# A transformer layer on 8 cores: VectorE and ScalarE instructions put in another order at the borders between stages

### Which function is being tuned?

```python
x = L0_attn_t                                   # (16, 4096, 1024) f32, two sequences a core
n = layernorm(x)
qkv = n @ W_qkv.T + b_qkv
attn = softmax(Q @ K.T / sqrt(1024))            # 4096 x 4096 for each sequence
x = x + layernorm(attn @ V)
y = layernorm(x)
h = silu(y @ wg.T) * (y @ wu.T)                 # hidden 3072, weights int / 127
x = x + layernorm(h @ wd.T)
```

### What was edited?

In the first sequence the layernorm of the last tile (j = 7) of blocks 0 to 2 leaves the block's end: its statistics go into the third score iteration of the next block (i = 2) and its scaling into the fourth (i = 3), on both engines behind what these iterations have. That of block 3, with the statistics of the second layernorm of sequence 0's last tile, goes behind the first two value tiles of sequence 1. At the feed-forward beginning ScalarE copies the partial results of row 1 ahead of the last layernorm's scale. At each change of groups the three parts of output tile 8g+4 and the input sums are interleaved, and the third sum goes behind `dve_zb`. At the end the parts of the last two output tiles are interleaved. The stores follow the new order. No work is added or removed.

```diff
--- before.py
+++ after.py
@@ -1226,6 +1226,10 @@
             if i == 1 and b > 0:
                 act_ry(e, s * NT + 8 * b - 1)
             act_e11(e, n)
+            if s == 0 and b > 0 and i == 2:
+                act_rs_x(e, NT + 8 * b - 1)
+            elif s == 0 and b > 0 and i == 3:
+                act_norm_x(e, NT + 8 * b - 1)
             if i + 1 < NP:
                 act_s5(e, n + 1)
         n = n0 + NP - 1
@@ -1236,11 +1240,14 @@
             here = j < 7 or (s == 0 and b == 3)
             if here:
                 act_rz(e, s * NT + 8 * b + j)
-            if s == 0:
+            if s == 0 and j < 7:
                 act_rs_x(e, NT + 8 * b + j)
                 act_norm_x(e, NT + 8 * b + j)
             if here:
                 act_ry(e, s * NT + 8 * b + j)
+        if s == 0 and b == 3:
+            act_rs_x(e, 2 * NT - 1)
+            act_norm_x(e, 2 * NT - 1)
 
     def act_silu_a(e, g, r):
         e.wait_ge(p2_mm, fn(g, r) + 1)
@@ -1267,10 +1274,12 @@
         act_s5(e, fn(0, 0), 0, 0)
         act_y(e, fn(0, 0), 0, 0)
         act_rz(e, NSEQ * NT - 1)
+        act_s5(e, fn(0, 1), 0, 1)
+        act_y(e, fn(0, 1), 0, 1)
         act_ry(e, NSEQ * NT - 1)
         for g in range(NCG):
             for r in range(NH):
-                if g + r > 0:
+                if g > 0 or r > 1:
                     act_y(e, fn(g, r), g, r)
                 if r > 0:
                     act_silu_b(e, g, r - 1)
@@ -1278,7 +1287,7 @@
                     act_rd(e, 8 * g - 2)
                     act_rd(e, 8 * g - 1)
                 act_silu_a(e, g, r)
-                if r + 1 < NH:
+                if r + 1 < NH and g + r > 0:
                     act_s5(e, fn(g, r + 1), g, r + 1)
             act_y(e, fn(g, 24), g, 24)
             act_silu_b(e, g, 23)
@@ -1354,6 +1363,7 @@
         if o == 0 and s > 0:
             for i in range(3):
                 e.wait_ge(z_st[i], 16 * ((s * NT - i + 2) // 3))
+            e.wait_ge(x2_set, s * NT)
         if o >= 2:
             e.wait_ge(stat_mm, m - 1)
         sq, bt = accs[o % 2], accb[o % 2]
@@ -1534,6 +1544,10 @@
                 dve_den(e, n - 1, 1)
             if i == 1 and b > 0:
                 dve_y(e, zt)
+            if s == 0 and b > 0 and i == 2:
+                dve_stat_x(e, NT + 8 * b - 1)
+            elif s == 0 and b > 0 and i == 3:
+                dve_nmr_x(e, NT + 8 * b - 1)
         dve_den(e, n0 + NP - 1, 0)
         dve_den(e, n0 + NP - 1, 1)
         for j in range(8):
@@ -1541,19 +1555,19 @@
             here = j < 7 or (s == 0 and b == 3)
             if here:
                 dve_z_stat(e, n)
-            if s == 0:
+            if s == 0 and j < 7:
                 dve_stat_x(e, NT + 8 * b + j)
-            elif j < 6:
+            elif s == 1 and j < 6:
                 dve_wprep1(e, 6 * b + j, j % 3)
             if here:
                 dve_z_sum(e, n)
-            if s == 0:
+            if s == 0 and j < 7:
                 dve_nmr_x(e, NT + 8 * b + j)
-            if here:
+            if here and 8 * b + j < 31:
                 dve_y_stat(e, n)
             if s == 1 and j < 6:
                 dve_wprep2(e, 6 * b + j, j % 3)
-            if here:
+            if here and 8 * b + j < 31:
                 dve_y(e, n)
             if b < 3 and 2 <= j < 6:
                 dve_tq(e, s * NB + b + 1, j - 2, s, b)
@@ -1603,6 +1617,11 @@
                 if s > 0 and o < 7:
                     for j in range(4):
                         dve_values(e, s, o, j)
+                        if s == 1 and o == 0 and j == 1:
+                            dve_y_stat(e, NT - 1)
+                            dve_stat_x(e, 2 * NT - 1)
+                            dve_y(e, NT - 1)
+                            dve_nmr_x(e, 2 * NT - 1)
                 dve_keys(e, s, o)
             k = s * NB
             dve_values(e, s, 7, 0)
@@ -1782,25 +1801,34 @@
                 if r < 27:
                     dve_ds1(e, g, r - 23, 0, 12)
                     dve_ds3(e, g, r - 23, 0, 12)
-                elif g + 1 < NCG:
+                if r == 27 and g + 1 < NCG:
+                    dve_out_stat(e, 8 * g + 4)
                     e.wait_ge(x2_ld, 16 * (g + 2))
                     e.wait_ge(p5_mm, fn(g, 26) + 1)
                     dve_tx1(e, g + 1)
+                    dve_out_sum(e, 8 * g + 4)
                     dve_tx3(e, g + 1)
-                    e.wait_ge(p6_mm, fn(g, 26) + 1)
-                    dve_tx2(e, g + 1)
-                dve_out(e, 8 * g + 2 * (r - 25))
+                    dve_out_end(e, 8 * g + 4)
+                else:
+                    dve_out(e, 8 * g + 2 * (r - 25))
                 dve_zb(e, fn(g, r))
                 if r < 27:
                     dve_ds2(e, g, r - 23)
                     dve_ds4(e, g, r - 23)
+                elif g + 1 < NCG:
+                    e.wait_ge(p6_mm, fn(g, 26) + 1)
+                    dve_tx2(e, g + 1)
                 dve_out(e, 8 * g + 2 * (r - 25) + 1)
                 dve_wb(e, fn(g, r), g, r)
                 if r == 27 and g + 1 < NCG:
                     e.wait_ge(p3_mm, fn(g, 26) + 1)
                     dve_tx4(e, g + 1)
-        dve_out(e, 62)
-        dve_out(e, 63)
+        dve_out_stat(e, 62)
+        dve_out_sum(e, 62)
+        dve_out_stat(e, 63)
+        dve_out_end(e, 62)
+        dve_out_sum(e, 63)
+        dve_out_end(e, 63)
 
 
 
@@ -1873,12 +1901,12 @@
                         pool_wprep(e, b, j)
                 for j in range(8):
                     n = s * NT + 8 * b + j
-                    if s == 0 and j == 7 and b < 3:
-                        pool_store_x1(e, 8 * b + j)
                     pool_store_z(e, n)
-                    if s == 0 and (j < 7 or b == 3):
+                    if s == 0 and j < 7:
                         pool_store_x1(e, 8 * b + j)
                     pool_store_x2(e, n)
+                    if s == 0 and j == 7:
+                        pool_store_x1(e, 8 * b + j)
                     if s == 1 and j + 3 < 6:
                         pool_wprep(e, b, j + 3)
         e.wait_ge(wd_ld, 16 * NH)
```

### Where does the old version spend its time?

The page is one execution under the profiler, slowest core; times in us unless marked ns, Lnnn a source line. Parts: engine busy times, 40 slices in busy tenths (PEclk is TensorE's granted clock), DMA queues, the critical chain, the costliest instruction groups (busy, mean ns, idle before and its releaser), DMA issues.

```text
span 4032.7 us, 60527 instructions; the slowest of 8 cores (4024.1 to 4032.7 us)
## 1 busy us (share of the span) xinstructions
PE 3938.9 (98%) x18634; PEld 1801.4 (45%) x18634; DVE 2177.2 (54%) x3468; ACT 1389.3 (34%) x2505; POOL 234.2 (6%) x339
## 2 busy tenths in 40 slices
PE   7899999999999999999999999999999999999998
PEld 3444444444444444444444444444444444444443
DVE  5376555655555655555555445464645455464645
ACT  5465243433323350505141232323232323323231
POOL 0000000000010001010101040000000000000000
PEclk9899999999999999999999999999999999999999
DMA  8645454454546657475656654455353645454551
GB/s 208 184 185 169 150 173 155 159 157 151 162 150 143 154 144 206 143 190 168 164 187 165 211 156 162 132 149 169 118 178 108 189 114 182 121 176 127 168 148 68
DMA packets 302578, 639.39 MB, mean 159 GB/s; under 512 B 143296, under 2 KB 161728, under 8 KB 298176
## 3 DMA queue, kind: packets, MB, share of 16 engines
q1 hardware_dynamic: 256112, 476.12, 40.9%
q0 software_dynamic: 46160, 159.40, 12.6%
HBM read 472.92 MB, written 162.53 MB: 158 GB/s over the span
## 4 chain that ended last, share of the span: by engine, by line
PE 94%; DVE 2%; DMA 2%; issue 1%; ACT 1%; DVEq 0%; ACTq 0%; SPq 0%; POOL 0%; POOLq 0%
PE xw L862 22%; PE pvk L656 5%; PE pvk L629 5%; PE xw L932 4%; PE yv L913 4%; PE xw L878 4%; PE yv L894 4%; PE xw L903 4%; PE xw L922 4%; PE yv L886 4%; PE xw L765 3%; PE yv L755 3%; PE xw L738 3%; PE xw L800 3%; PE xw L789 3%; PE yv L780 3%
## 5 line engine op out<-in xcount | busy, mean ns | idle before, releaser
L862 PE MATMUL xw<-v,p 128*128 128x512 bf16 x4096 | 891.2, 379 | 0.0
L862 PEld LDWEIGHTS xw<-v,p 128*128 128x128 bf16 x4096 | 400.9, 98 | 481.3
L1434 DVE TENSOR_TENSOR xw<-xw,s 128x512 f32<-128x512 f32 x352 | 246.1, 699 | 430.9 <-PE xw L932 315.2
L1108 ACT ACTIVATE yv<-xw 128x512 f32<-128x512 f32 x352 | 204.9, 582 | 528.8 <-PE xw L878 228.6
L1428 DVE TENSOR_TENSOR yv<-xw,s 128x512 f32<-128x512 f32 x352 | 244.4, 694 | 234.1 <-PE xw L789 198.8
L1649 DVE SCALAR_TENSOR_TENSOR hact<-xw,silu 128x512 bf16<-128x512 f32 x192 | 132.8, 692 | 323.7 <-ACT silu L1257 323.6
L1451 DVE TENSOR_TENSOR acc<-acc,p 128x1024 f32<-128x1024 f32 x248 | 301.6, 1216 | 10.7 <-ACT p L1119 6.1
L1100 ACT ACTIVATE s<-yv 128x512 f32<-128x512 f32 x352 | 210.1, 597 | 184.8 <-PE yv L990 81.4
L1251 ACT ACTIVATE silu<-yv 128x512 bf16<-128x512 f32 x192 | 114.7, 597 | 368.0 <-PE yv L886 368.0
L629 PE MATMUL pvk<-wv,xq 128*128 128x512 bf16 x1024 | 232.9, 385 | 3.0 <-DVE v L1328 3.0
L656 PE MATMUL pvk<-xq,mt 128*128 128x512 bf16 x960 | 210.7, 379 | 1.1 <-ACT mt L1192 1.1
(11 more groups left out here) (186 smaller groups left out, 5362.2 us busy)
## 6 DMA issues: line engine op xcount, KB each, us to landing
ring<-wc_d SPq DMA_DIRECT2D x192, 512.0 KB, 4.5
ring<-wc_d SPq DMA_DIRECT2D x192, 384.0 KB, 3.6
ring<-kc_d SPq DMA_DIRECT2D x128, 512.0 KB, 4.8
ring<-kc_d SPq DMA_DIRECT2D x128, 384.0 KB, 3.5
tt<-t SPq DMA_DIRECT2D x64, 512.0 KB, 5.1
z_d<-tt POOLq DMA_DIRECT2D x64, 512.0 KB, 3.6
tt<-z_d SPq DMA_DIRECT2D x64, 512.0 KB, 4.4
out<-tt POOLq DMA_DIRECT2D x64, 512.0 KB, 3.2
```

Source lines behind the costliest of these rows:

```text
L862: ins = e.matmul(out=xw[j % 2][:, hf * 512:(hf + 1) * 512], lhsT=p[:, ti * 1024 + j * 128:ti * 1024 + (j + 1) * 128], rhs=v[:, ti * 1024 + ...
L1434: e.tensor_tensor(out=pw[i], in0=px[i], in1=s5[i][:], op=ALU.add).then_inc(wb_set, 1)
```

### How fast was the old version?

| of the span of core 5 | before |
|---|---|
| TensorE busy | 3938.9 us, 98% |
| VectorE busy | 2177.2 us, 54% |
| ScalarE busy | 1389.3 us, 34% |
| TensorE waits before L629 for VectorE's `v` (L1328), once, at 1181 us | 3.0 us |
| TensorE waits before L922 for ScalarE's `yv` (L1108), longest, at 2261 us | 3.4 us |
| TensorE waits before L789 for ScalarE's `yv` (L1108), longest, at 962 us | 2.1 us |
| TensorE waits before L913 for VectorE's `tt` (L1725), 7 times | 10.6 us in all |
| last matmul group begins (L979) | 4011.96 us |

### What did the forecast say?

The prediction took TensorE, 98% busy, to bound the kernel. From 4031.2 us it took 14 us of gains and added 27 us for three blocks and 9 us for group changes: 4053 us, range 4036 to 4067 us.

### Faster or slower?

The kernel needs nearly the same time, 0.48% more.

The kernel after takes 4051.16 us (median of five, 4050.58 to 4051.88) against 4031.2 us. The ratio is 1.0048 with a 95% interval of 1.0036 to 1.006: 20 us slower, clear of noise and far inside 2%. The prediction said 4053 us. Some executions of any of these kernels are disturbed: the clock of a whole die is lower in them; they are left out of every ratio here, every profiled execution is undisturbed, and with the blocks put back (the first experiment) it is the only undisturbed one of four, so that no ratio is given there.

What follows compares the result with a forecast made beforehand.

Steps and rivals of the forecast that it cites:

- Step 1: Sequence 0, third and fourth score iterations: ScalarE's copies come late behind scale and scaling, TensorE waits 3.1 and 2.4 us.
- Step 2: Same score iterations: each wait also costs clock, 1.5 to 2 us more, so 9 us per block, 27 us in all.
- Step 3: Seven feed-forward group changes: late statistics and two input sums delay the second tile's sum, 1.2 us each, 9 us lost.
- Step 4: Waits at the stage borders and the last two output tiles: the moves and interleaving win together 14 us.
- Change of sequences: TensorE's wait of 3.0 us at 1181 us, with half clock behind it, goes wholly: about 5 us won.
- Feed-forward beginning: At 2261 us some 4 of 7 us are won, since first silu copies and VectorE's adds still come late.
- The wait at 962 us: TensorE's wait of 2.1 us at a block's end, with half clock behind it, goes wholly: about 4 us won.
- End: Last two output tiles: interleaving their parts gives 1 us.
- The rival: ScalarE's and VectorE's slack absorbs the moved tile, group changes keep their time, only gains remain: 4017 us, about 1 in 8.

Runs made afterwards that it cites:

- the first experiment: Against the kernel after, the last tile's layernorm of blocks 0 to 2 goes back to the block's end; 4028.62 us in the profiled execution, no ratio.

### Why was the prediction right in sum, and where its terms were off?

**The main cause.** The change put two ScalarE parts of the next sequence's layernorm, a scale of 0.5 us and a scaling of 1.24 us, into two score iterations, each in front of the copies that TensorE's next product group needs, and each waiting for a VectorE result that comes late in the same iteration. ScalarE keeps program order, so the copies waited too: TensorE stood 2.9 and 2.1 us in each of three blocks of the first sequence, and after most of these waits it ran at half clock for some microseconds. Together that is 7 to 8 us a block and 23 us in all. With this part alone put back the kernel took 4028.6 us against 4050.6 us; with the same work left in the score iterations but each part one iteration behind the one that it waits for, it took 4027.6 us. So the cost was the waiting, not the work. Beside it the changes of feed-forward groups cost 6.1 us, and the other parts of the change won 8.4 us, which leaves the 20 us.

**Step 1, the wait in program order.** The prediction followed the new chain through one iteration: accumulation, statistics, scale, two copies, and compared its end with the time at which the product group had been ready. It said 3.1 and 2.4 us; 2.9 and 2.1 us were measured. The Trainium skill states the rule behind it (PSUM — Partial Sum Buffer, "Engine vs sequencer instructions": the queues of ScalarE and VectorE are strictly first in, first out); this trace agrees, with ScalarE idle for 4.54 us in front of a 0.29 us instruction while a copy with ready input stood behind it.

**Step 2, the clock.** It added 1.5 to 2 us to each wait. The three blocks took 23.5 us more than with each part an iteration behind its input (+23.0 against -0.5 us), which is 7.8 us a block; less 5.0 us of waits, 2.8 us are left, 1.4 us for each wait where 1.5 to 2 us were said. One reason is that the clock did not fall after every wait: on the slowest core it fell after five of six, and over 776 to 784 us, around the wait of 2.88 us in the second of the three blocks, the granted clock stayed at 1.00, where it was 0.79 over 555 to 563 us, around the same wait in the first. Over 550 to 575 us the mean granted clock was 0.86, where the kernel with the blocks put back has 1.00. After the wait of 2.88 us the weight loads came 0.43 us apart (559.52, 559.95, 560.38) in place of 0.22 us, which is half of the full clock. The Trainium skill (TensorE: Matmul & The Clock Gate, Part 1: The HAM clock gate) names two states, 1.2 and 2.4 GHz, and the trace agrees: 0.43 and 0.22 us are a ratio of two.

**Step 3, the changes of feed-forward groups.** It said that the first output tile's late statistics and two input sums of 1.2 us behind them make the second tile's sum late, at 1.2 us a change and 9 us in all. The mechanism was right, and with the third input sum alone moved from in front of the second tile to behind it the loss vanished (6.1 us to 0.2 us). The size was off by a third: 0.85 us a change. The tile's sum began 0.2 us after TensorE's weight loads of L1008 began before the change (2467.26 and 2467.03) and 2.2 us after with it (2481.29 and 2479.09), so it came 2.0 us later where the prediction had it 2.6 us later, from 2468.5 to 2471.1.

**Step 4, the gains, said to be 14 us.** This term was too large; about 8.4 us were found on the median core.
- Change of sequences: 5 us said, 4.2 us measured. TensorE's wait of 3.0 us is gone, and the clock stays at 1.00. Core by core it is 4.6 to 4.8 us on seven cores and 2.9 us on core 4, whose clock had stayed at 1.00 there before the change too.
- Feed-forward beginning: 4 us said, 2.8 us measured. The wait of 3.4 us is replaced by two of 1.1 us, for the first silu copy and for VectorE's add behind it, both foreseen.
- The wait at 962 us, at the end of a block: 4 us said, next to nothing found on six of eight cores. This is the step that failed: it priced the wait from the slowest core's trace, with the lowered clock behind it, and it set the waits of the new order at nothing. All eight cores have the wait, 1.1 to 2.2 us there and 0.8 to 1.7 us at the two block ends before, since at each of them VectorE waits 2.5 to 3.8 us for the tile's load. What only the slowest core, core 5, had is the lowered clock; core 3 waited 2.2 us too and kept the full clock. Both as the trace of the kernel before has them, core 3 first:

```profile
953.45 0.69 DVE L1310 BATCH_NORM_STATS2 st_a<-xr 128x6 f32<-128x512 f32 x1 [3.81 <-DMA xr<-t]
...
958.74 1.02 PE L789 MATMUL xw<-tq,ring 128*128 128x512 bf16 x4 [2.21 <-ACT yv L1108]
```
```profile
961.98 1.02 PE L789 MATMUL xw<-tq,ring 128*128 128x512 bf16 x4 [2.15 <-ACT yv L1108]
```

  And the windows of 950 to 980 us, with the granted clock third from the end (1.00 on core 3, 0.94 on core 5):

```profile
950.00:980.00 30.00, 27.79 (x129) 12.26 (x127) 17.06 (x27) 15.28 (x29) 2.16 (x4) 1.00 0.50 159
```
```profile
950.00:980.00 30.00, 27.85 (x122) 12.13 (x121) 15.84 (x28) 13.76 (x26) 3.23 (x6) 0.94 0.48 151
```

  With the tile moved and each of its parts an iteration behind its input, the block's wait for the load is gone, and the block took 2.6 us less than before on core 5, 1.1 us less on core 3 and 0.0 to 0.6 us less on the other six. A wait of 0.7 us for VectorE's output sum, which this order has at each block's end, takes part of it back; where some 0.4 us more went stays open. So the load's wait belongs to the order, but it was worth little without the lowered clock.
- End: 1 us said, 1.0 us measured behind the last matmul group, and 0.4 us within the last group, not foreseen.

**The sum.** Gains too large by 6 us (14 us said, 8.4 us found) and losses too large by 7 us (36 us said, 29 us found) nearly cancelled: 22 us said, 20 us measured. That the forecast came within 2 us is therefore partly luck. The rival, that slack absorbs the moved tile, was wrong in the place chosen and right one or two iterations later. The parts at the sequences' change, the feed-forward beginning and the end alone gave 0.9981 of before (0.9968 to 0.9995).

### What carries over to other kernels?

An instruction of little urgency may be put in front of an urgent one only where its input is ready by then: count the chain from its producer on the other engine, not its own duration. Here 0.5 us of scale cost 2.9 us of TensorE, and one iteration later it cost nothing. Before a wait is counted as a gain, look at all cores, whether they have it and whether their clock falls behind it, and look which wait the new order puts in its place: here every core had the wait, one alone had the lowered clock, and removing the wait gave 2.6 us on that core and 0.0 to 0.6 us on six others.

### What did the runs show of the hardware that was not expected?

The same wait can lower TensorE's clock on one core and not on another. Before the change all eight cores wait 3.0 us at the change of sequences; over 1165 to 1190 us the granted clock is 0.93 on seven of them and 1.00 on core 4. At the feed-forward beginning TensorE has the same two waits of about 1.1 us, 2 us apart, in the kernel after and in all four experiments, on every core. Over 2240 to 2290 us the mean granted clock was 0.97 on one of eight cores of the kernel after and 1.00 on the other seven; it was 0.97 on four of eight with the blocks put back, and on six with only the parts at the sequences' change, the feed-forward beginning and the end left in. The stage's gain, as the median of the cores, lies between 1.8 and 2.9 us in the five kernels. How much of this spread is the clock's stays open, since in some traces TensorE also waits 0.7 to 2.0 us for a weight load before L913. In the fourth block of the first sequence in the kernel after, the granted clock over 940 to 1020 us is 0.96 on six cores and 0.98 on two. Of the two, core 0 lost 6.9 us against before and core 5, whose clock had fallen there before the change too, 4.1 us; the six lost 7.3 to 8.4 us, for the same instructions and waits.
